# Attention scores as four products over 64 rows side by side, keys in two blocks, copies and statistics reordered

## The chip, the cores and the metric

The kernel runs on one core of a Trainium2 chip (the chip has eight). The metric is the device time of one execution in microseconds (us), the median of several executions. Engines are called by the names that the profile uses: PE (TensorE, matrix products; PEld is its weight load), DVE (VectorE), ACT (ScalarE), POOL (GpSimd) and SP (SyncE, which issues most transfers).

## The reference

32 images with 16 patches of 768 values and 32 text tokens each become 48 tokens of 192 values per image, 1536 tokens in all. One attention layer with 12 heads of 16 values follows, and then a mixture of 8 experts with two experts per token. Cut to what the change touches:

```python
q = rope(X @ Wq + bq); k = rope(X @ Wk + bk); v = X @ Wv + bv      # X: layernorm of (32, 48, 192)
scores = einsum('bqhd,bkhd->bhqk', qh, kh) / sqrt(16)              # 12 heads of 16, causal
weights = softmax(where(causal, scores, -inf))
h = h + einsum('bhqk,bkhd->bqhd', weights, vh).reshape(B, S, D) @ Wo + bo
...
# then: layernorm, 2 of 8 experts per token (capacity 480), silu(g) * u, down product, weighted sum
```

## The kernel before

The kernel is written engine by engine: each engine has its own list of instructions in program order, and semaphores order the engines against each other. Nothing plans the order at build time; it is the order of the loops in the text.

The tokens lie in 12 tiles of 128 (tile t) and in 16 pairs of images of 96 tokens (pair j). A group is three tiles or four pairs. The attention stage is one loop, `for j in range(NPAIR + 2)`, that is written once in each engine's list. Turn j of it works on several pairs at once, so that the steps of one pair are spread over three turns. On PE a turn holds, in this order:

- `values(j-2)`: 12 products of the turned probabilities with the values
- `v_product(j-1)`: the value projection
- `scores(j)`: the causal mask is put into PSUM (`sc[0]`) by products with an identity, and the scores are added to it
- `turn_probs(j-1)`: six transposes of the probabilities into `sc[1]`
- `qk_product(t)` for the tile that `MULTIPLIED` names
- `turn_attention(j-2)`, `turn_qk(t)` (by `TURNED`: keys, then queries, into the same two banks `sc[1]`), `project(t)` (by `PROJECTED`), `turn_x(t)` (by `X_TURNED`), `positions` (by `ROUTED`)

DVE's turn holds `divide(j-2)`, `residual`, `shift(j)` (maximum and difference of the scores), `norm2`, `route`, `statistics` (by `STATISTICS`), `norm1` (by `X_TURNED`), `rotate` and `assign`. ACT's turn holds `copy_v`, `copy_probs`, `exponent(j)`, `copy_attention`, then `copy_x`, `copy_k` and `copy_q`. In turns of `MULTIPLIED`, `copy_attention` stands behind `exponent`. POOL's turn holds the scatters, `power2`, `rstd` (with `STATISTICS`), `rotated` (by `MULTIPLIED`) and `weights`.

A pair's queries lie in `qT` in three blocks of 128 rows, four heads to a block, each head in a strip of 32 rows of which 16 are zero. `kbd` holds four copies of the keys, copy i filled in rows 32i to 32i+31 alone and zero elsewhere (POOL zeroes it once at the start, and `copy_k` fills the strips with four copies of 32 rows). A product of 128 rows with 4 x 48 columns thus gives the scores of four heads.
After the loop come three late tiles, the gathering of the experts' rows and the eight experts, from about 155 us to the end, in which PE is busy throughout.

Of the kernel before, what the change touches and what calls it, by code (L numbers as in the profile page):

```python
# [15 lines left out]
P = 128  # L16
# [6 lines left out]
D = 192  # L23
# [24 lines left out]
ORDER = [0, 2, 4, 6, 1, 3, 5, 7, 8, 10, 9, 11]  # L48
# [71 lines left out]
def build(nc, patches, hinit, posb, tokb, tokw, wqkg, wv, wo, wot, gate, w13, w2, normw,  # L120
          rope, mask, small, order, ident, places, out):
    slots = nc.dram_tensor("slots", (E * CAP, ROW), F32, kind="Internal").ap()
    with ExitStack() as ctx:
# [53 lines left out]
        keys = sb("keys", [P, max(4 * 4 * GTOK, E * CC * ROW)])  # L177
        kbd = keys[:, 0:4 * 4 * GTOK].rearrange("p (a b j k) -> p a b j k", a=2, b=2, j=4)
# [12 lines left out]
        kk = sb("kk", [P, 2 * P])  # L191
# [57 lines left out]
        q_o, k_o = sc[1][:, 0, 0:3 * P], sc[1][:, 1, 0:2 * P]  # L249
# [18 lines left out]
        s_kzero = sem("keys_zeroed"); s_zeroed = sem("rows_zeroed"); s_zero = sem("zero_ready")  # L268
# [128 lines left out]
        def _(pe):  # L397
# [26 lines left out]
            def turn_qk(t):  # L424
                pe.wait_ge(s_k, t + 1)
                if t >= 1:
                    pe.wait_ge(s_kbd, 4 * t)
                for n in range(2):
                    mm = pe.transpose(k_o[:, n * P:(n + 1) * P], kk[:, n * P:(n + 1) * P], ident_sb[:, :])  # L429
# [8 lines left out]
            def v_product(j):  # L438
                pe.wait_ge(s_xT, max([GT] + [t + 1 for i, t in X_TURNED.items() if i <= j]))
# [11 lines left out]
            def scores(j):  # L451
                pe.wait_ge(s_qT, last_tile(j) + 1)
                pe.wait_ge(s_kbd, 4 * (last_tile(j) + 1))
# [4 lines left out]
                causal = maskb_sb[:, :].unsqueeze(1)  # L458
                for lo in (0, HALF):
                    pe.matmul(bank[lo:lo + HALF, 0, :].rearrange("p (g c) -> p g c", g=2)[:, :, 0:4 * S],  # L460
                              identb_sb[:, lo:lo + HALF], causal.to_broadcast([P, 8, S]), start=True, stop=False)
                for lo in (0, HALF):
                    pe.matmul(bank[lo:lo + HALF, 1, 0:4 * S],
                              identb_sb[:, lo:lo + HALF], causal.to_broadcast([P, 4, S]), start=True, stop=False)
                for n in range(3):
                    c0 = (n % 2) * 256
                    for two in range(2):
                        lo, cols = two * HALF, slice(at + two * S, at + (two + 1) * S)
                        mm = pe.matmul(bank[lo:lo + S, n // 2, c0:c0 + 4 * S], qT[:, g, n, cols],  # L469
                                       kbd[:, g, n // 2, :, cols], start=False, stop=(n >= 1))  # L470
                mm.then_inc(s_sc, 1)

            def turn_probs(j):
                pe.wait_ge(s_exp, j + 1)
                for p in range(HEADS // 2):
                    mm = pe.transpose(sc[1][:, p // 3, (p % 3) * P:(p % 3 + 1) * P],  # L476
                                      pr[:, j % 2, 2 * p:2 * p + 2, :].rearrange("p a b -> p (a b)"), ident_sb[:, :])
                    if p % 3 == 2:
                        mm.then_inc(s_pt, 1)

            def values(j):
# [7 lines left out]
                for p in range(HEADS // 2):  # L489
                    for two in range(2):  # L490
                        lo = two * HALF
                        mm = pe.matmul(val_o[lo:lo + HALF, p * w:(p + 1) * w], pT[:, j % 2, p, lo:lo + HALF],  # L492
# [71 lines left out]
            for j in range(NPAIR + 2):  # L564
# [9 lines left out]
                if 1 <= j <= NPAIR:  # L574
                    pe.wait_ge(s_qT, max(t + 1 for i, t in TURNED.items() if i < j))
                    pe.wait_ge(s_kbd, 4 * max(t + 1 for i, t in TURNED.items() if i < j))
# [148 lines left out]
        def _(act):  # L725
# [74 lines left out]
            act.wait_ge(s_kzero, 1)  # L800
# [3 lines left out]
            for j in range(NPAIR + 2):  # L804
# [69 lines left out]
        def _(dve):  # L874
            dve.memset(idle_sb[:, :], 0.0).then_inc(s_idle, 1)
            dve.memset(place_sb[:, :], 0.0).then_inc(s_pre, 1)
            dve.memset(qp[:, :], 0.0)
            dve.memset(xn[:, :, D + 1:2 * P], 0.0)
# [69 lines left out]
            def shift(j):  # L948
                dve.wait_ge(s_sc, j + 1)
                if j >= 1:  # L950
                    dve.wait_ge(s_exp, j)
                both = sc[0][:, :, :].rearrange("p a c -> p (a c)")
                three = both[:, 0:768].rearrange("p (g c) -> p g c", c=256)[:, :, 0:4 * S]
                four = three.rearrange("p g (h k) -> p g h k", k=S)
                dve.tensor_reduce(mx[:, :].rearrange("p (g h) -> p g h", g=3), four, AX.X, ALU.max).then_inc(s_mx, 1)  # L955
# [395 lines left out]
```

## Time and profile before

| | us |
|---|---|
| median of 3 runs | 287.13 (285.71 to 287.72) |
| profiled execution, its own time | 286.62 |
| its span, from the first to the last instruction | 284.7 |
| mean granted PE clock | 0.95 |
| PE busy | 251.3 (88%) |
| DVE busy | 167.9 (59%) |
| ACT busy | 125.0 (44%) |
| POOL busy | 140.0 (49%) |

The profile is of one execution. Its own time is 1.9 us over its span and 0.5 us below the median. The granted clock is a share of 2.4 GHz: 1.00 is 2.4 GHz and 0.50 is 1.2 GHz. A busy time of PE holds the modelled ends of its products, so that it overstates PE's work.

### The profile page before, as it was taken

What the parts mean: (1) busy time and instruction counts of PE and PEld (TensorE: products, weight loads), DVE (VectorE), ACT (ScalarE), POOL (GpSimd) and SP (SyncE); (2) the same over time, 40 slices, a digit from 0 to 9 for tenths busy, and PEclk for the clock granted to TensorE, in tenths of its full rate; (3) what the DMA queues carried; (4) which work ended last, traced back from release to release, by engine and by line L of the source; (5) the groups of instructions that cost most, each with busy time, mean ns of one, the idle gap of its engine ahead of it and who ended that gap; (6) DMA issues with size and microseconds to landing.
All of it is one profiled execution on the core that took longest, in us unless ns stands there. A gap on an engine that the chain in (4) does not pass through costs nothing.

```text
span 284.7 us, 5590 instructions
## 1 busy us (share of the span) xinstructions
PE 251.3 (88%) x2020; PEld 207.2 (73%) x2020; DVE 167.9 (59%) x479; ACT 125.0 (44%) x285; POOL 140.0 (49%) x171
## 2 busy tenths in 40 slices
PE   7889599878899989869699999999999999999930
PEld 2767477656687767657554898989898989899930
DVE  5546427656887787885684258565666566563310
ACT  0233355635666468953243246253544445453100
POOL 7332402352378647837876407380817272736560
PEclk9999959989999999986979999999999999999995
DMA  7951699970000211111259299581827273422231
GB/s 232 301 178 35 146 218 208 217 157 2 0 34 31 68 46 40 54 41 45 76 176 215 67 222 216 92 242 15 229 29 225 30 209 49 81 28 26 26 39 13
DMA packets 27177, 31.01 MB, mean 109 GB/s; under 512 B 3212, under 2 KB 23504, under 8 KB 27151
## 3 DMA queue, kind: packets, MB, share of 16 engines
q1 hardware_dynamic: 19871, 24.61, 33.4%
q0 software_dynamic: 5760, 5.38, 11.4%
q10 hardware_dynamic: 1520, 0.67, 1.0%
q8 instruction: 16, 0.26, 0.4%
q14 instruction: 10, 0.08, 0.1%
HBM read 20.34 MB, written 10.08 MB: 107 GB/s over the span
## 4 chain that ended last, share of the span: by engine, by line
PE 70%; DVE 11%; ACT 6%; issue 5%; DMA 3%; POOL 2%; SPq 0%; POOLq 0%; DVEq 0%; ACTq 0%
PE bank L652 14%; PE scores L469 5%; PE scores L638 5%; PE scores L639 5%; PE scores L632 4%; PE scores L631 4%; PE scores L635 4%; PE bank L492 4%; PE scores L476 3%; PE bank L446 3%; PE bank L618 2%; DMA early<-in_tokw 2%; ACT keys L752 2%; PE bank L421 2%; PE bank L511 2%
## 5 line engine op out<-in xcount | busy, mean ns | idle before, releaser
L1300 POOL DMA_INDIRECT out_rows<-blank,tok x32 | 55.9, 1748 | 61.1 <-DVE blank L1154 51.3
L863 ACT ACTIVATE blank<-scores 128x480 f32<-128x480 f32 (+1 forms) x36 | 19.0, 527 | 62.3 <-PE scores L639 62.3
L652 PE MATMUL bank<-w_sb,blank 128*120 128x192 f32 x256 | 43.3, 326 | 0.3 <-DVE blank L1165 0.3
L652 PEld LDWEIGHTS bank<-w_sb,blank 128*120 128x120 f32 x256 | 41.3, 183 | 0.6 <-issue 0.5
L1165 DVE TENSOR_TENSOR blank<-blank,scores 128x480 f32<-128x480 f32 (+1 forms) x36 | 21.6, 599 | 30.2 <-ACT blank L863 30.2
L1253 POOL DMA_INDIRECT slots<-rows,slot x24 | 25.2, 1050 | 10.7 <-issue 6.9
L631 PE MATMUL scores<-z0h,wah 128*128 128x480 f32 (+1 forms) x72 | 26.9, 374 | 0.0
L638 PE MATMUL scores<-z,wbh 128*128 128x480 f32 (+1 forms) x72 | 25.9, 359 | 0.3 <-DVE z L1144 0.3
L1199 POOL TENSOR_TENSOR kk<-rc,rs 128x192 f32<-128x192 f32 x12 | 7.2, 599 | 37.8 <-DVE rs L944 37.8
L635 PE MATMUL scores<-z0l,wah 128*128 128x480 f32 (+1 forms) x72 | 25.7, 357 | 0.0
L632 PE MATMUL scores<-z0h,wal 128*128 128x480 f32 (+1 forms) x72 | 25.7, 357 | 0.0
L639 PE MATMUL scores<-z,wbl 128*128 128x480 f32 (+1 forms) x72 | 25.6, 356 | 0.0
L1154 DVE SCALAR_TENSOR_TENSOR blank<-bank,keys,blank 120x192 f32<-120x192 f32 x32 | 11.9, 413 | 19.6 <-PE bank L652 19.3
L776 ACT COPY pT<-scores 128x384 f32<-128x384 f32 x32 | 13.8, 482 | 20.4 <-PE scores L476 20.4
L955 DVE TENSOR_REDUCE mx<-scores 128x12 f32<-128x576 f32 x16 | 12.0, 751 | 16.6 <-PE scores L469 16.6
L469 PE MATMUL scores<-keys,qT 128*48 128x192 f32 x192 | 21.3, 363 | 0.0
L752 ACT COPY keys<-scores 32x256 f32<-32x256 f32 x48 | 17.4, 362 | 3.3 <-PE scores L429 2.3
L492 PE MATMUL bank<-vbd,pT 128*64 128x34 f32 x384 | 15.5, 235 | 2.3 <-DVE count L1037 2.3
L492 PEld LDWEIGHTS bank<-vbd,pT 128*64 128x64 f32 x384 | 13.7, 148 | 5.0 <-issue 5.0
L469 PEld LDWEIGHTS scores<-keys,qT 128*48 128x48 f32 x192 | 13.4, 138 | 3.7
L1217 POOL TENSOR_TENSOR dev<-vp,small_sb 128x3 f32<-128x3 f32 x12 | 11.5, 961 | 8.9 <-DVE vp L987 8.8
L638 PEld LDWEIGHTS scores<-z,wbh 128*128 128x128 f32 x72 | 13.6, 189 | 2.5 <-DVE z L1144 0.9
(168 smaller groups left out, 532.8 us busy)
## 6 DMA issues: line engine op xcount, KB each, us to landing
early<-in_w SPq DMA_DIRECT2D x8, 512.0 KB, 4.8
early<-in_w SPq DMA_DIRECT2D x16, 256.0 KB, 6.3
keys<-slots SPq DMA_DIRECT2D x9, 378.8 KB, 9.1
w_sb<-in_w SPq DMA_DIRECT2D x8, 384.0 KB, 3.5
slots<-blank SPq DMA_DIRECT2D x1, 3030.0 KB, 18.6
early<-in_patches SPq DMA_DIRECT2D x4, 384.0 KB, 8.2
h_all<-in_hinit SPq DMA_DIRECT2D x1, 864.0 KB, 6.9
early<-in_tokw SPq DMA_DIRECT2D x1, 576.0 KB, 5.9
```

Source lines behind the costliest of these rows:

```text
L469: mm = pe.matmul(bank[lo:lo + S, n // 2, c0:c0 + 4 * S], qT[:, g, n, cols], kbd[:, g, n // 2, :, cols], start=False, stop=(n >= 1))
L492: mm = pe.matmul(val_o[lo:lo + HALF, p * w:(p + 1) * w], pT[:, j % 2, p, lo:lo + HALF], vbd[:, j % 2, two, p, :, :].rearrange("p a b -> p ...
L631: pe.matmul(o, wah[:, par, cols], z0h[:, par, some], start=True, stop=False)
L632: pe.matmul(o, wal[:, par, cols], z0h[:, par, some], start=False, stop=False)
L635: pe.matmul(o, wah[:, par, cols], z0l[:, par, some], start=False, stop=False)
L638: pe.matmul(o, wbh[:, par, cols], z1[:, par, some], start=False, stop=False)
L639: mm = pe.matmul(o, wbl[:, par, cols], z1[:, par, some], start=False, stop=True)
L652: mm = pe.matmul(o, hT[:, m, c * CR:(c + 1) * CR], w2_sb[:, par, m, :], start=(m == 0), stop=(m == MH - 1))
L752: act.copy(kbd[32 * n:32 * n + 32, g, :, n, lo:lo + P], k_o[32 * n:32 * n + 32, :].rearrange("p (b k) -> p b k", b=2)).then_inc(s_kbd, 1)
L1165: dve.tensor_tensor(hT[:, i % MH, some], sg[:, i % 2, some], up_bank[2 * (i % 2) + 1][:, some], ALU.mult).then_inc(s_hT, 1)
L1253: pool.indirect_dma_start(out=slots, out_offset=bass.IndirectOffsetOnAxis(ap=slot[:, 2 * t + k:2 * t + k + 1], axis=0), in_=rows[:, t, :], ...
L1300: pool.indirect_dma_start(out=out, out_offset=bass.IndirectOffsetOnAxis(ap=tok[:, e, c:c + 1], axis=0), in_=yw[e % 2][:, c, :], in_offset= ...
```

## The change

Four things change together.

1. Scores. `scores(j)` puts the mask into rows 0 to 63 and 64 to 127 with products over 64 rows (four products of 288 columns in place of two of 384 and two of 192). The scores are products over 64 rows with 2 x 48 columns: per block of four heads two images times two halves of rows, so twelve products of 96 columns in place of six of 192. The upper half of the rows writes to bank 0 of `sc[0]`, the lower half to bank 1. Four neighbouring products use four different quarters of the array.
2. Keys. `kbd` has two copies in place of four. POOL's `rotated` writes the keys into four blocks of 128 columns of a wider `kk`, with zeros between (set once by DVE); `turn_qk` turns four blocks in place of two, zeros with them; `copy_k` is one copy of 128 x 512 in place of four of 32 x 256. The zeroing of `kbd` by POOL is gone.
3. Smaller shapes: probabilities are turned from 112 rows, `copy_probs` copies 336 columns in place of 384, `values` and `divide` leave out the 16 unused rows.
4. Order. `copy_k` and `copy_q` come ahead of `copy_x`. `statistics` of groups 2 and 3 move from turns 4 and 7 to turns 3 and 5 (POOL's `rstd` with them). Tile 3's `norm1` and `turn_x` move from the end of turn 1 into turn 2 (DVE ahead of `shift(2)`, PE where `qk_product(3)` stood), and `qk_product(3)` goes to the end of turn 2, ahead of `turn_x(4)`. The order of the heads (`ORDER`) follows the new layout.

```diff
-X_TURNED = {j - 1: t for j, t in MULTIPLIED.items() if t >= GT}
+X_TURNED = {j - 1: (t,) for j, t in MULTIPLIED.items() if t > GT}
+X_TURNED[2] = (3, 4)
-STATISTICS = {1: 1, 4: 2, 7: 3}
+STATISTICS = {1: 1, 3: 2, 5: 3}
...
-        kbd = keys[:, 0:4 * 4 * GTOK].rearrange("p (a b j k) -> p a b j k", a=2, b=2, j=4)
+        kbd = keys[:, 0:8 * GTOK].rearrange("p (g a b k) -> p g a b k", g=2, a=2, b=2)
...
-        kk = sb("kk", [P, 2 * P])
+        kk = sb("kk", [P, 4 * P + HALF])
...
-                for n in range(2):
+                for n in range(4):
                     mm = pe.transpose(k_o[:, n * P:(n + 1) * P], kk[:, n * P:(n + 1) * P], ident_sb[:, :])
...
+                halves = (slice(0, HALF), slice(HALF, P))
+                for r, half in enumerate(halves):
+                    causal = maskb_sb[half, :].unsqueeze(1).to_broadcast([HALF, HEADS // 2, S])
+                    for lo in (0, HALF):
+                        pe.matmul(bank[lo:lo + HALF, r, 0:HEADS // 2 * S], identb_sb[half, half], causal, start=True, stop=False)
                 for n in range(3):
-                    c0 = (n % 2) * 256
                     for two in range(2):
                         lo, cols = two * HALF, slice(at + two * S, at + (two + 1) * S)
-                        mm = pe.matmul(bank[lo:lo + S, n // 2, c0:c0 + 4 * S], qT[:, g, n, cols],
-                                       kbd[:, g, n // 2, :, cols], start=False, stop=(n >= 1))
-                mm.then_inc(s_sc, 1)
+                        for r, half in enumerate(halves):
+                            mm = pe.matmul(bank[lo:lo + S, r, 2 * n * S:2 * (n + 1) * S], qT[half, g, n, cols],
+                                           kbd[half, g, n // 2, :, cols], start=False, stop=(n == 2))
+                            if n == 2 and two == 1:
+                                mm.then_inc(s_sc, 1)
...
-                if j in MULTIPLIED:
+                if j == 2:
+                    pe.wait_ge(s_v, 2 * j)
+                    turn_x(3)
+                elif j in MULTIPLIED:
                     qk_product(MULTIPLIED[j])
...
+                if j == 2:
+                    qk_product(3)
                 if j in X_TURNED:
                     pe.wait_ge(s_v, 2 * j)
-                    turn_x(X_TURNED[j])
+                    turn_x(X_TURNED[j][-1])
...
-                for n in range(4):
-                    act.copy(kbd[32 * n:32 * n + 32, g, :, n, lo:lo + P],
-                             k_o[32 * n:32 * n + 32, :].rearrange("p (b k) -> p b k", b=2)).then_inc(s_kbd, 1)
+                act.copy(kbd[:, g, :, :, lo:lo + P], k_o.rearrange("p (a b k) -> p a b k", a=2, b=2)).then_inc(s_kbd, 1)
...
-                if j in X_TURNED:
-                    copy_x(X_TURNED[j])
                 if j in TURNED:
                     copy_k(TURNED[j])
                     copy_q(TURNED[j])
+                for t in X_TURNED.get(j, ()):
+                    copy_x(t)
...
+            dve.memset(kk[:, :], 0.0)
...
+                if j == 2:
+                    norm1(3)
                 if j < NPAIR:
                     shift(j)
...
-            pool.memset(keys[:, 0:4 * 4 * GTOK], 0.0).then_inc(s_kzero, 1)
...
-                pool.tensor_tensor(kk[:, 0:D], rc[:, D:2 * D], rs[:, D:2 * D], ALU.add)
-                pool.tensor_tensor(kk[:, D:2 * P], rc[:, D + D0:2 * D], rs[:, D + D0:2 * D], ALU.add).then_inc(s_k, 1)
+                pool.tensor_tensor(blocks(0), apart(rc), apart(rs), ALU.add)
+                pool.tensor_tensor(blocks(1), twice(rc), twice(rs), ALU.add).then_inc(s_k, 1)
```

## Rows read from the trace of the kernel before

**Rows 1.** The page, part 4: shares of the chain that ended last, by engine.

```profile
PE 70%; DVE 11%; ACT 6%; issue 5%; DMA 3%; POOL 2%; SPq 0%; POOLq 0%; DVEq 0%; ACTq 0%
```

**Rows 2.** Stretches: turns 2 to 7, 9, 10, 15; busy (x instructions) PE PEld DVE ACT POOL, clock.

```profile
35.99:43.75 7.76, 7.76 (x72) 5.84 (x71) 2.70 (x7) 4.50 (x12) 0.00 (x0) 0.65 0.94 218
43.75:50.37 6.62, 6.62 (x80) 5.25 (x79) 4.52 (x12) 2.98 (x8) 1.93 (x5) 1.00 0.91 214
50.37:59.50 9.13, 7.00 (x80) 5.16 (x79) 5.58 (x22) 4.59 (x12) 3.58 (x7) 1.00 1.00 207
59.50:68.73 9.23, 8.35 (x80) 6.07 (x79) 5.97 (x21) 4.50 (x12) 2.99 (x7) 0.82 0.31 68
68.73:77.13 8.40, 6.47 (x85) 4.86 (x85) 6.28 (x26) 5.56 (x15) 2.60 (x7) 1.00 0.00 0
77.13:83.55 6.42, 6.39 (x77) 5.16 (x77) 5.12 (x19) 4.72 (x14) 4.48 (x11) 1.00 0.02 5
...
89.43:96.05 6.62, 6.21 (x76) 4.71 (x75) 5.09 (x18) 4.53 (x12) 4.98 (x8) 1.00 0.15 50
96.05:103.50 7.45, 6.28 (x85) 4.91 (x85) 6.20 (x26) 3.80 (x10) 2.64 (x7) 1.00 0.25 81
...
127.26:135.45 8.19, 7.59 (x68) 6.13 (x68) 5.17 (x11) 2.80 (x7) 6.20 (x8) 0.62 0.11 40
```

**Rows 3.** Timeline of PE in turn 3: start, length, line, tiles, shapes, count.

```profile
43.75 0.89 PE L492 MATMUL bank<-vbd,pT 128*64 128x34 f32 x24
...
45.15 0.34 PE L460 MATMUL scores<-maskb_sb,identb_sb 128*64 128x384 bf16 x2
...
45.40 1.15 PE L469 MATMUL scores<-keys,qT 128*48 128x192 f32 x12
...
46.48 0.88 PE L476 MATMUL scores<-ident_sb,pr 128*128 128x128 f32 x6
...
47.19 0.82 PE L421 MATMUL bank<-wqkg_sb,xT 128*128 128x392 f32 x2
...
48.70 0.38 PE L429 MATMUL scores<-ident_sb,kk 128*128 128x128 f32 x2
```

**Rows 4.** ACT's copies by shape, 24 to 146 us: busy us, mean ns.

```profile
L752 ACT COPY keys<-scores 32x256 f32<-32x256 f32 x44 | 15.9, 362 | 0.8
...
L746 ACT COPY qT<-scores 128x384 f32<-128x384 f32 x11 | 5.3, 479 | 0.3
...
L741 ACT COPY xT<-bank 128x256 f32<-128x256 f32 x9 | 3.4, 372 | 12.2 <-PE bank L413 12.2
```

**Rows 5.** Waits of PE, 24 to 142 us: total us, times, longest.

```profile
PE bank L413 <- issue: 4.4, 4, 2.6
PE scores L460 <- ACT qT L746: 3.6, 4, 1.0
...
PE bank L492 <- DVE count L1037: 2.3, 3, 0.8
PE bank L527 <- DVE hots L1020: 1.6, 1, 1.6
```

**Rows 6.** Timeline: turn_x(3) on PE; statistics and norm1(6) of turn 4 on DVE.

```profile
35.40 0.66 PE L413 MATMUL bank<-ident_sb,xn 128*128 128x128 f32 x2 [2.59 <-issue]
...
55.75 0.87 DVE L907 BATCH_NORM_STATS2 stats<-h_all 128x6 f32<-128x192 f32 x3
...
58.68 0.38 DVE L924 TENSOR_SCALAR xn<-h_all,mv,dev 128x192 f32<-128x192 f32 x1 [1.51 <-POOL dev L1191]
```

**Rows 7.** Timeline of turn 9 (from 89.43): shift, exponent, projection.

```profile
92.39 0.74 DVE L955 TENSOR_REDUCE mx<-scores 128x12 f32<-128x576 f32 x1
...
93.96 0.68 ACT L768 ACTIVATE pr<-sm 128x576 f32<-128x576 f32 x1 [0.31 <-DVE sm L957]
...
94.95 0.61 PE L511 MATMUL bank<-wo_sb,oT 128*128 128x200 f32 x2 [0.41 <-ACT oT L782]
```

**Rows 8.** Timeline, first microseconds: POOL's zeroing of the keys.

```profile
0.72 5.22 POOL L1186 MEMSET keys<- 128x6144 f32 x1 [0.29 <-POOLq L1340]
```

More of the change, by code:

```diff
@@ L174, in build @@
         zero_sb = blank[0:CR, 0:CC * ROW].rearrange("p (c r) -> p c r", r=ROW)
-        keys = sb("keys", [P, max(4 * 4 * GTOK, E * CC * ROW)])
-        kbd = keys[:, 0:4 * 4 * GTOK].rearrange("p (a b j k) -> p a b j k", a=2, b=2, j=4)
+        keys = sb("keys", [P, max(8 * GTOK, E * CC * ROW)])
+        kbd = keys[:, 0:8 * GTOK].rearrange("p (g a b k) -> p g a b k", g=2, a=2, b=2)
         zs = keys[0:CR, 0:E * CC * ROW].rearrange("p (e c r) -> p e c r", e=E, c=CC)
@@ L438, in v_product @@
             def v_product(j):
-                pe.wait_ge(s_xT, max([GT] + [t + 1 for i, t in X_TURNED.items() if i <= j]))
+                pe.wait_ge(s_xT, max([GT] + [t[-1] + 1 for i, t in X_TURNED.items() if i <= j]))
                 if j >= 1:
@@ L475, in turn_probs @@
                 for p in range(HEADS // 2):
[L476 to L477 removed]
+                    mm = pe.transpose(sc[1][:, p // 3, (p % 3) * P:(p % 3) * P + HALF + S],
+                                      pr[0:HALF + S, j % 2, 2 * p:2 * p + 2, :].rearrange("p a b -> p (a b)"),
+                                      ident_sb[0:HALF + S, 0:HALF + S])
                     if p % 3 == 2:
@@ L490, in values @@
                     for two in range(2):
-                        lo = two * HALF
-                        mm = pe.matmul(val_o[lo:lo + HALF, p * w:(p + 1) * w], pT[:, j % 2, p, lo:lo + HALF],
+                        some = slice(two * HALF, (HALF, HALF + S)[two])
+                        mm = pe.matmul(val_o[some, p * w:(p + 1) * w], pT[:, j % 2, p, some],
                                        vbd[:, j % 2, two, p, :, :].rearrange("p a b -> p (a b)"), start=True, stop=True)
@@ L575, in _ @@
                     pe.wait_ge(s_qT, max(t + 1 for i, t in TURNED.items() if i < j))
-                    pe.wait_ge(s_kbd, 4 * max(t + 1 for i, t in TURNED.items() if i < j))
+                    pe.wait_ge(s_kbd, max(t + 1 for i, t in TURNED.items() if i < j))
                     turn_probs(j - 1)
-                if j in MULTIPLIED:
+                if j == 2:
+                    pe.wait_ge(s_v, 2 * j)
+                    turn_x(3)
+                elif j in MULTIPLIED:
                     qk_product(MULTIPLIED[j])
@@ L799, in _ @@
             copy_x(1)
-            act.wait_ge(s_kzero, 1)
             copy_k(0)
@@ L948, in shift @@
             def shift(j):
-                dve.wait_ge(s_sc, j + 1)
+                dve.wait_ge(s_sc, 2 * (j + 1))
                 if j >= 1:
                     dve.wait_ge(s_exp, j)
[L952 to L955, printed above, removed]
+                four = sc[0][:, :, 0:HEADS // 2 * S].rearrange("p g (h k) -> p g h k", k=S)
+                dve.tensor_reduce(mx[:, :].rearrange("p (g h) -> p g h", g=2), four, AX.X, ALU.max).then_inc(s_mx, 1)
                 dve.wait_ge(s_mx, j + 1)
-                dve.tensor_tensor(sm[:, :].rearrange("p (g h k) -> p g h k", g=3, k=S), four,
-                                  mx[:, :].rearrange("p (g h) -> p g h", g=3).unsqueeze(3).to_broadcast([P, 3, 4, S]),
+                dve.tensor_tensor(sm[:, :].rearrange("p (g h k) -> p g h k", g=2, k=S), four,
+                                  mx[:, :].rearrange("p (g h) -> p g h", g=2).unsqueeze(3).to_broadcast([P, 2, HEADS // 2, S]),
                                   ALU.subtract).then_inc(s_sh, 1)
@@ L962, in divide @@
                 dve.wait_ge(s_pv, j + 1)
-                o4 = val_o.rearrange("p (h d) -> p h d", h=HEADS)
-                dve.reciprocal(rden[:, :], o4[:, :, HD]).then_inc(s_den, 1)
+                used = slice(0, HALF + S)
+                o4 = val_o[used, :].rearrange("p (h d) -> p h d", h=HEADS)
+                dve.reciprocal(rden[used, :], o4[:, :, HD]).then_inc(s_den, 1)
                 dve.wait_ge(s_den, j + 1)
@@ L1118, in _ @@
                 if j in X_TURNED:
-                    norm1(X_TURNED[j])
+                    norm1(X_TURNED[j][-1])
                 if j in MULTIPLIED:
@@ L1198, in rotated, with blocks, apart, twice @@
                     pool.wait_ge(s_kt, t)
-                pool.tensor_tensor(kk[:, 0:D], rc[:, D:2 * D], rs[:, D:2 * D], ALU.add)
-                pool.tensor_tensor(kk[:, D:2 * P], rc[:, D + D0:2 * D], rs[:, D + D0:2 * D], ALU.add).then_inc(s_k, 1)
+                def blocks(a):
+                    x = kk[:, 2 * P * a:2 * P * a + 320].rearrange("p (b x) -> p b x", b=2)
+                    return x[:, :, 0:P].rearrange("p b (c d) -> p b c d", c=2)[:, :, :, 0:32]
+                def apart(x):
+                    return x[:, D:D + D0].rearrange("p (c b d) -> p b c d", c=2, b=2)
+                def twice(x):
+                    return x[:, D + D0:2 * D].rearrange("p (b d) -> p b d", b=2).unsqueeze(2).to_broadcast([P, 2, 2, 32])
+                pool.tensor_tensor(blocks(0), apart(rc), apart(rs), ALU.add)
+                pool.tensor_tensor(blocks(1), twice(rc), twice(rs), ALU.add).then_inc(s_k, 1)
                 if t >= 1:
```

25 lines of the change are left out of this document (9 added, 16 removed).

## The prediction

> **What bounds the kernel now.** I read the chain that ended last first [rows 1]: 70% of it is PE. Most of that is the experts, which the change does not touch, so what counts is the attention loop. For it I read stretches from one `values` to the next, one per turn [rows 2]. The reader should see two kinds of turn. In turns 3 and 7 PE is busy all the time (6.62 of 6.62 us, 6.39 of 6.42): these get shorter with PE's work. In turns 4, 5 and 6 a turn lasts 8.4 to 9.2 us: PE is stopped, or runs at half clock (0.82 granted on average in turn 5, 0.65 in turn 2, 0.62 in turn 15; the levels are 1.2 and 2.4 GHz). Turns 9 and 10 lie between: 6.62 and 7.45 us with PE busy 6.2.
>
> PE's waits [rows 5] name the stops. `turn_x` waits 4.4 us in four places, 2.59 of them in turn 1 [rows 6], behind statistics on DVE, `rstd` on POOL and `norm1` on DVE. The mask product of `scores` waits 3.6 us in four places (turns 1, 4, 5, 6) for ACT's `copy_q`, which stands behind `copy_x` and four `copy_k`. The routing turns wait for DVE (2.3 and 1.6 us).
>
> What sets turn 9 is the chain of DVE and ACT [rows 7]: the turn begins at 89.43, `shift` starts 2.96 us later (behind `divide` and `residual`), `exponent` 4.53 later, and `project` starts 5.52 later, having waited for `copy_attention`, which stands behind `exponent`. From there to the next turn it is 1.1 us. None of this gets shorter with PE's products.
>
> **The scores, S.** From the mask's start to the first transposes it is 1.33 us (45.15 to 46.48 [rows 3]). The products run in pairs already: six transposes of 128 columns take 0.71 us (46.48 to 47.19), so that a float32 column costs some 0.85 ns with the first start left out, and at that rate twelve products of 192 columns would take 1.96 us; they have 1.08 (45.40 to 46.48). So the two images, in different column halves, run side by side: six rounds of 0.163 us, 0.98, and 0.10 is left for the change from half-width to full-width products. The mask takes 0.25.
> - All four quarters abreast: the mask 0.125, six rounds of half the columns 0.49, the 0.10 as before and another 0.10, because the product over 64 rows is a new shape behind `v_product`: 0.82. S = 0.51 saved.
> - Row halves one after the other: mask 0.25, scores 0.98, changes 0.20: S = -0.10.
> - Bound by the number of products: 24 products of `values` end within 0.89 us [rows 3], 0.037 each; 24 of them with mask and changes come to 1.22. S = 0.11.
>
> No row shows products over different row halves. I take S = 0.50: the nearest row is the score products' own, where column halves run fully abreast, and a quarter differs from that only in the rows. The Trainium skill, TensorE: Matmul & The Clock Gate, section "Measured speedup vs the span model", gives 3.07 times for four row tiles; by that two halves would give about 1.5 times (an estimate), and S would be 0.35.
>
> **Other prices.** Four `copy_k` of 0.362 are 1.45 us. Copies of 256 and 384 columns take 0.372 and 0.479 [rows 4], so 512 columns take about 0.59: 0.86 less per tile on ACT. Two more transposes of keys cost PE 0.22 per tile (128 columns at 0.85 ns, 0.11 each). Probabilities from 112 rows save at most 16/128 of six transposes, 0.08. A turn bound by PE that turns a key tile thus saves 0.50 - 0.22 + 0.08 = 0.36. POOL's two additions for `kk` move 256 elements before and after: nothing either way (the ends are a few tenths on POOL, which waits for DVE's `rotate`). POOL's zeroing [rows 8] ends at 5.9 us, while everything still waits for the first transfers; DVE's new zeroing of `kk` lies in the same time. If that cover were gone it would cost half a microsecond.
>
> **Turns 0 to 3.** Up to `values(0)` at 35.99 the change takes away: two sets of scores (1.0), the 1.0 us wait for `copy_q` in turn 1, the wait of 2.59 and the half-clock `turn_x(3)` behind it (0.6), less 0.3 for key transposes. Turn 2 begins about 31.1. But the wait goes somewhere. Tile 3's statistics still need the patch tokens placed and 2.93 us from their start to `norm1` (58.68 - 55.75 [rows 6]), so `norm1(3)` ends near 34.3, at most 1 us earlier than now. It now stands ahead of `shift(2)` on DVE. Behind it come `shift(2)`, `exponent(2)` and `copy_attention(0)` (2.56 us from shift to oT, by 94.95 - 92.39 [rows 7]), then `copy_x(3)` (0.37 [rows 4]), and `qk_product(3)` waits for that: 37.2. PE has done `turn_x(3)` at 34.6 and stands for some 2.5 us. That is as long as the stop that it replaces, behind which the clock was low. At half clock `qk_product(3)` and `turn_x(4)` take 3.3 us, turn 3 begins at 40.6 in place of 43.75 and takes 6.9: turn 4 begins 2.9 us earlier than now. At full clock it would be 5.1. I take 3.0.
>
> **Turns 4 to 16.**
> - Turn 4 (9.13): ACT's wait goes (`copy_k`, `copy_q` early and short), the wait for `norm1(6)` goes (its statistics are a turn earlier, in a turn where DVE is busy 4.52 us of 6.62 [rows 2]), and what is late next is turn 9's chain: 6.65. Gain 2.5.
> - Turn 5 (9.23, partly at half clock because of turn 4's stop): the same chain, with the statistics of group 3 now on DVE ahead of `norm1(7)`, 1.4 us: 7.0. Gain 2.2.
> - Turn 6 (8.40): then bound by DVE as turn 10 is (7.45). Gain 0.95.
> - Turns 7, 8, 11, 12, 13: bound by PE (in 8, 12 and 13 with ACT's copies of the probabilities, which start earlier with it): 0.36 each, 1.8.
> - Turns 9, 10, 14: DVE's chain; nothing. PE merely waits longer.
> - Turn 15 (8.19 at clock 0.62): S is twice as large at half clock. Gain 1.1.
> - Behind the loop: gathering the rows needs POOL's last scatters, which do not get faster; I give back 0.3.
>
> Sum: 3.0 + 2.5 + 2.2 + 0.95 + 1.8 + 1.1 - 0.3 = 11.25.
>
> **The clock.** Turn 15's low clock came behind a stop of 1.6 us (`positions` waiting for `hots` [rows 5]). In turns 6 and 10 PE will stop in the same places for about 1.8 and 1.5 us together, where it now had 0.8 beside smaller stops and the clock held. Should it fall, turn 7 or 11 runs its first products at half speed: `values`, `v_product` and scores take some 2 us more. I count one such spell: -2.0. That leaves 9.25: 286.6 - 9.25 = 277.4 for the profiled execution, and with the median 0.5 above it 277.9; between this and the 275.9 without a spell I say **277**.
>
> **Rivals.**
> - The row halves do not run abreast, or the count of products binds. Price: 0.4 to 0.6 in about nine PE-bound turns and twice that in turn 15, 4 to 6 us. Nothing speaks for it but the absence of rows; against it speaks the pairing of column halves. 281 to 283. Chance 0.17. The Trainium skill, on the same page, section "Step-by-step: what each phase is for", states about 62 ns per product where the sequencer decodes each; by it 24 products would take 1.5 us and the scores would get slower. The 0.037 us per product in `values` speaks against it.
> - The clock does not fall where I expect it, neither in turn 2 nor later. For: stops of 0.8 to 1.0 us in turns 4 and 6 left it at 1.00 [rows 2, 5]. 271 to 273. Chance 0.13.
> - Slower: the low clock becomes the rule. Six turns (4, 5, 6, 9, 10, 14) are bound by DVE, and PE, with less to do, stands longer in each. If each stop brings a spell like turn 15's (8.19 against some 5.6 us for its work, 2.6), that is 15.6 us against a gain of 11.25: 291. It decides from about five spells on. Against it: turn 9 and 10 hold 1.00 with PE idle in both. Chance 0.03.
> - The gain in the loop is lost behind it: POOL's scatters and the gathering of rows set when the experts start. 3 us given back in place of 0.3: 280. Chance 0.05.
>
> **How the numbers follow.** The forecast has 0.62. Its own range, 274 to 280, comes from S between 0.35 and 0.51, none to two spells, and 3 to 5 us in turns 2 and 3. With the first two rivals the range is 271.5 to 282.5. One per cent, 2.9 us, is about what a measurement can tell from no change: faster (below 284.3) 0.93, same 0.04, slower 0.03.
>
> **What would show it.** In the profile after: score products starting in fours, mask to transposes 0.8 us (else S was wrong); no wait of the mask product for `copy_q`; `copy_k` near 0.59 us; PE waiting some 2.5 us in turn 2 for `copy_x(3)`; turns 4 and 5 near 6.7 and 7.0, 9 and 10 unchanged; clock below 1 behind turn 2 and behind 6 or 10. The prediction is wrong if turns 9 and 10 shrink too (then PE, not DVE's chain, bound them), or if the clock behaves otherwise.

## The result and the profile after

| | before | after |
|---|---|---|
| median (lowest to highest), 4 runs each | 287.43 (285.71 to 287.78) | 277.30 (275.79 to 280.95) |
| ratio, 95% interval | | 0.964 [0.956, 0.972] |
| second time, beside other runs of before | 285.29 (284.83 to 286.34), 7 runs | 278.38 (276.07 to 279.97), 4 runs |
| its ratio | | 0.978 [0.974, 0.982] |

The change saves 7 to 10 us. The two intervals just miss each other: before lies within 285 to 288 us here, the changed kernel is spread over 276 to 281. The ratios here and below leave out runs more than 1.5% above the fastest of their kernel (280.95 is one), the medians keep them. The first profiled execution of the changed kernel (280.95 us) ran at half clock from 117.9 to 141.8 us, that is from turn 15 to behind the loop; the rows below are of its second profile (276.07 us, span 274.3), which has the same order and lines, and which is the fastest of its four runs. The difference between the two profiled executions, which the account of the prediction goes by, is thus 286.62 - 276.07 = 10.55 us, at the upper end of what the medians show.

Stretches by turn (turns 2 to 7, 9, 10, 11, 15, 16), to be laid beside [rows 2]: start and end, length, then busy us (instructions) of PE, PEld, DVE, ACT, POOL, granted clock, DMA share, GB/s.

```profile
30.76:38.19 7.43, 5.54 (x85) 4.02 (x85) 3.65 (x13) 3.48 (x10) 1.34 (x1) 0.95 0.67 146
38.19:45.56 7.37, 7.37 (x94) 6.20 (x94) 5.14 (x18) 3.68 (x9) 2.34 (x5) 0.82 0.95 222
45.56:52.14 6.58, 6.43 (x95) 5.12 (x94) 5.37 (x20) 3.55 (x9) 3.37 (x8) 1.00 0.93 225
52.14:59.00 6.86, 6.61 (x94) 5.05 (x94) 5.68 (x23) 3.54 (x9) 3.08 (x7) 1.00 0.99 202
59.00:67.18 8.18, 6.20 (x99) 4.92 (x99) 6.88 (x29) 4.03 (x11) 3.71 (x8) 1.00 0.49 107
67.18:74.64 7.46, 7.46 (x91) 6.09 (x91) 4.64 (x14) 3.39 (x8) 5.46 (x12) 0.77 0.06 22
80.13:86.70 6.57, 5.85 (x87) 4.47 (x86) 5.09 (x18) 3.16 (x9) 3.37 (x5) 1.00 0.09 32
86.70:94.14 7.44, 5.95 (x99) 4.79 (x99) 6.18 (x26) 4.02 (x11) 2.68 (x7) 1.00 0.25 81
94.14:101.62 7.48, 7.47 (x92) 5.96 (x92) 4.65 (x14) 3.32 (x9) 5.33 (x12) 0.77 0.09 29
118.09:124.09 6.00, 5.59 (x80) 4.47 (x80) 5.08 (x11) 2.79 (x7) 4.44 (x6) 0.72 0.06 20
124.09:128.43 4.34, 3.46 (x55) 2.96 (x55) 2.87 (x14) 1.64 (x5) 3.30 (x4) 1.00 0.25 89
```

Turns 4 and 5 took 9.13 and 9.23 and take 6.58 and 6.86. Turns 9 and 10 (6.62, 7.45 before) have not moved, although PE is 0.3 us less busy in each: DVE's chain sets them. Turns 3, 7, 11 and 15 run at 0.72 to 0.82 of the clock; turns 7 and 11 had 1.00 before and are now longer than then (6.42 and 6.40). Turns 8, 12 and 13, not shown, went from 5.87, 5.65, 5.38 to 5.49, 5.27, 4.77.

PE in turn 9, for [rows 3]:

```profile
80.13 0.89 PE L493 MATMUL bank<-vbd,pT 128*64 128x34 f32 x24
81.04 0.87 PE L447 MATMUL bank<-wv_sb,xT 128*48 128x96 f32 x16
81.84 0.32 PE L463 MATMUL scores<-maskb_sb,identb_sb 64*64 64x288 bf16 x4
81.99 0.67 PE L468 MATMUL scores<-keys,qT 64*48 64x96 f32 x24
82.58 0.79 PE L476 MATMUL scores<-ident_sb,pr 112*128 112x112 f32 x6
```

The mask starts at 81.84 and the transposes at 82.58: 0.74 us, where it was 1.33. Taken apart, the records start in fours within 10 ns (81.987, 81.990, 81.994, 81.997), and the next four 83 ns later.

PE's waits, 24 to 142 us, for [rows 5]: total us, times, longest; and ACT's copies by shape for [rows 4].

```profile
PE bank L512 <- ACT oT L786: 3.2, 6, 0.9
PE bank L528 <- DVE hots L1023: 2.3, 1, 2.3
PE bank L493 <- DVE count L1040: 2.2, 3, 0.8
PE bank L422 <- ACT xT L747: 1.9, 1, 1.9
PE bank L414 <- issue: 1.3, 2, 0.7
...
PE bank L493 <- issue: 0.5, 1, 0.5
```

```profile
L757 ACT COPY keys<-scores 128x512 f32<-128x512 f32 x11 | 6.4, 583 | 0.6 <-PE scores L430 0.2
L752 ACT COPY qT<-scores 128x384 f32<-128x384 f32 x11 | 5.4, 487 | 0.0
```

The mask product's 3.6 us of waits for `copy_q` are gone, `turn_x` waits 1.3 in place of 4.4. New are the 1.9 us for `copy_x(3)` and 0.5 us "issue" inside `values` (PE stands there and waits for nothing that the profile shows); the wait for `hots` in turn 14 grew from 1.6 to 2.3, as PE comes earlier to it and turn 14 is no shorter. For [rows 6] and [rows 7], DVE ahead of `turn_x(6)` (turn 4) and the chain of turn 9:

```profile
48.53 0.74 DVE L957 TENSOR_REDUCE mx<-scores 128x12 f32<-128x576 f32 x1
49.30 0.76 DVE L959 TENSOR_TENSOR sm<-scores,mx 128x576 f32<-128x576 f32 x1
49.98 0.37 DVE L928 TENSOR_SCALAR xn<-h_all,mv,dev 128x192 f32<-128x192 f32 x1
...
83.10 0.74 DVE L957 TENSOR_REDUCE mx<-scores 128x12 f32<-128x576 f32 x1
...
84.67 0.68 ACT L772 ACTIVATE pr<-sm 128x576 f32<-128x576 f32 x1 [0.70 <-DVE sm L959]
...
85.61 0.60 PE L512 MATMUL bank<-wo_sb,oT 128*128 128x200 f32 x2 [0.70 <-ACT oT L786]
```

`norm1(6)` starts straight behind `shift(4)`: no statistics and no `rstd` stand ahead of it. In turn 9 `shift`, `exponent` and `project` start 2.97, 4.54 and 5.48 us after the turn's start; before it was 2.96, 4.53 and 5.52. PE only waits longer for them.

### The profile page after: what moved, and what is told of

The parts are those of the page before. It is cut to its first block, busy times and chain, and to the rows that moved or that the text cites. A ratio compares the mean times of both kernels' runs of the same rounds, so it can differ in the third digit from the quotient of the medians.

```text
span 279.1 us, 5985 instructions
## 1 busy us (share of the span) xinstructions
PE 248.4 (89%) x2236; PEld 209.3 (75%) x2236; DVE 167.5 (60%) x480; ACT 112.5 (40%) x249; POOL 134.5 (48%) x170
## 3 DMA queue, kind: packets, MB, share of 16 engines
q0 software_dynamic: 5760, 5.38, 11.7%
HBM read 20.34 MB, written 10.08 MB: 109 GB/s over the span
## 4 chain that ended last, share of the span: by engine, by line
PE 67%; DVE 15%; issue 5%; DMA 4%; ACT 3%; POOL 3%; SPq 0%; POOLq 0%; DVEq 0%; ACTq 0%
PE bank L658 14%; PE bank L493 5%; PE scores L644 5%; PE scores L645 5%; PE scores L637 5%; PE scores L638 5%; PE scores L641 5%; PE bank L447 3%; PE bank L512 2%; DMA early<-in_tokw 2%; PE scores L476 2%; PE bank L711 2%; PE bank L624 2%; PE bank L405 2%; DVE mx L957 2%
## 5 line engine op out<-in xcount | busy, mean ns | idle before, releaser
L765 ACT COPY vbd<-bank 48x192 f32<-48x192 f32 x32 | 10.3, 321 | 23.2 <-PE bank L447 22.9
L493 PE MATMUL bank<-vbd,pT 128*48 128x34 f32 (+1 forms) x384 | 16.8, 237 | 2.8 <-DVE count L1040 2.3
L493 PEld LDWEIGHTS bank<-vbd,pT 128*48 128x48 f32 (+1 forms) x384 | 14.8, 149 | 5.8 <-issue 5.8
L447 PE MATMUL bank<-wv_sb,xT 65*48 65x96 f32 (+1 forms) x256 | 17.6, 275 | 0.0
L1213 POOL TENSOR_TENSOR kk<-rc,rs 128x128 f32<-128x128 f32 x12 | 5.5, 462 | 25.0 <-DVE rs L948 25.0
L1231 POOL TENSOR_TENSOR dev<-vp,small_sb 128x3 f32<-128x3 f32 x12 | 11.5, 961 | 12.3 <-DVE vp L990 10.0
L780 ACT COPY pT<-scores 128x336 f32<-128x336 f32 x32 | 12.8, 441 | 10.3 <-PE scores L476 10.0
L772 ACT ACTIVATE pr<-sm 128x576 f32<-128x576 f32 x16 | 11.0, 684 | 11.1 <-DVE sm L959 11.1
```

Of the source, the lines that this page charges most:

```text
L447: mm = pe.matmul(v_o[odd * HALF:odd * HALF + S, two * D // 2:(two + 1) * D // 2], xT[0:(P, D1 + 1)[n], n, g, lo + two * S:lo + (two + 1) * S],
L493: mm = pe.matmul(val_o[some, p * w:(p + 1) * w], pT[:, j % 2, p, some], vbd[:, j % 2, two, p, :, :].rearrange("p a b -> p (a b)"), start=T ...
```

## The experiments

Theory 1: the gain is the sum of stops that the order and the short `copy_k` take away, and of about 0.4 us per PE-bound turn from scores that run four abreast; turns set by DVE gain nothing; the low clock behind PE's remaining stops takes some of it back. Rivals: one of the two halves gives it all; the row halves do not run abreast; the clock alone makes the difference.

**a0_same.** The changed kernel again, without an edit.

> The changed kernel once more, unchanged, timed beside the kernel before. All theories: 276 to 279 us. What is asked is which of the features of its first profile come again. If the 0.5 to 0.75 us stop inside the products of `values` in turn 6 belongs to the program, turn 6 is 8.1 to 8.3 us again; if it was chance, about 7.5. If the spell of low clock over turns 15, 16 and 17 (24 us long there) belongs to the program, those turns last 7.8, 6.6 us again with a clock near 0.5; else turn 15 takes some 6.

278.38 us (276.07 to 279.97). The stop inside `values` came again at the same product (turn 6: 8.18 us), so it belongs to the program. The long low clock over turns 15 to 17 did not.

**order_only, scores_only.** Before with part 4 alone; the changed kernel with part 4 undone (the order of the heads stays with the layout in both).

```diff
 order_only, against before
+X_TURNED[2] = (3, 4)
...
+STATISTICS = {1: 1, 3: 2, 5: 3}
...       and the lines for j == 2, and copy_x behind copy_k and copy_q
 scores_only, against after
-X_TURNED[2] = (3, 4)
...
+STATISTICS = {1: 1, 4: 2, 7: 3}
...       and the lines for j == 2, and copy_x ahead of copy_k and copy_q
```

> The kernel before with part 4 alone (copy_k and copy_q ahead of copy_x, statistics in turns 3 and 5, tile 3 in turn 2); scores, keys and shapes as before. Theory 1 (the gain is the sum of stops taken away by the order and of about 0.4 us per PE-bound turn from the products): the stops of turns 1, 4, 5 and 6 go in part, since four copy_k still take 1.45 us; turns 4 and 5 about 7.0 to 7.4, turn 8, 11, 12 as before; 281 to 283 us, 4 to 6 us below the kernel before. Rival A (the products abreast and the short copy_k give nearly all): 285 to 287. Rival B (the order gives nearly all): 277 to 279.

> The changed kernel with the order of the kernel before (part 4 undone); scores, keys and shapes are the new ones. Theory 1: turns 7, 8, 11, 12, 13 gain 0.36 each, turn 15 about 1, turns 0 and 1 about 1, the wait of the mask product for copy_q falls from 1.0 to some 0.2 in turns 1, 4, 5, 6, while the stops before turn_x(3) and turn_x(6) stay: 280 to 283 us. Rival A (products and copy_k give nearly all): 277 to 279. Rival B (the order gives nearly all): 285 to 287. If the two parts add up, the gains of this kernel and of order_only make 10 us together.

281.21 us (278.24 to 281.80), ratio 0.983 [0.977, 0.989], and 279.37 (278.33 to 281.28), 0.978 [0.975, 0.981]: 4.1 and 5.9 us below before. order_only lies where Theory 1 had it, turns 4 and 5 too (7.03 and 7.16; turns 8, 11 and 12 stay at 5.88, 6.40 and 5.66), and above the 277 to 279 and below the 285 to 287 of the rivals: neither half gives it all. scores_only came out below the 280 to 283 of Theory 1 and just above the 277 to 279 of Rival A, so that by itself it does not tell these two apart. The two gains add up to 10.0, against 6.9 for both together in the same comparison and 10.1 in the first; with a spread of 4 us in the changed kernel that is as near as it can be told. In order_only the mask product still waits 1.3 us for `copy_q`, in scores_only no longer: the order alone does not do away with a `copy_k` of 1.45 us, the short copy does. scores_only has a turn 4 of 10.08 us. Its PE rows there:

```profile
51.71 0.49 PE L429 MATMUL scores<-ident_sb,kk 128*128 128x128 f32 x3
54.69 0.37 PE L429 MATMUL scores<-ident_sb,kk 128*128 128x128 f32 x1 [2.49 <-issue]
```

PE stands for 2.49 us between the third and the fourth transpose of one loop, where no semaphore is waited for. It looks like the stop in turn 6 of the changed kernel.

**undo_copies, undo_tile3, undo_stats.** The changed kernel with one reorder undone each.

```diff
 undo_copies: in the loop of ACT
+                for t in X_TURNED.get(j, ()): copy_x(t)
                 if j in TURNED: copy_k(TURNED[j]); copy_q(TURNED[j])
-                for t in X_TURNED.get(j, ()): copy_x(t)
 undo_tile3
-X_TURNED[2] = (3, 4)      and the lines for j == 2 on PE and DVE
 undo_stats
-STATISTICS = {1: 1, 3: 2, 5: 3}
+STATISTICS = {1: 1, 4: 2, 7: 3}
```

> The changed kernel with copy_x ahead of copy_k and copy_q again. Theory 1: copy_k is one short copy now, so the mask product of `scores` waits only 0.1 to 0.4 us for copy_q in turns 1, 4, 5 and 6 in place of 1.0; some 1 us in all at most, which the spells of clock hide: 277 to 279.5 us. Rival (the order of the copies is what took the 3.6 us of waits away): the wait is 0.8 to 1.0 again in each, 279.5 to 281.

> The changed kernel with tile 3 back at the end of turn 1 (norm1, turn_x and qk_product of tile 3 where they were). Theory 1: the stop of 2.6 us before turn_x(3) in turn 1 comes back, the wait of 1.9 us for copy_x(3) in turn 2 goes, turn 2 takes some 6.3 in place of 7.4; a spell of low clock follows the stop in turn 2 or 3 just the same. So the reorder of tile 3 only moves a stop: turn 4 begins 0.5 to 2 us later than in the changed kernel, 278 to 280 us. Rival (the reorder of tile 3 gains what the forecast said, about 3 us): 280 to 282.

> The changed kernel with the statistics of groups 2 and 3 back in turns 4 and 7. Theory 1: turn_x(6) in turn 4 waits 1.2 to 1.5 us for norm1(6) behind the statistics and rstd, turn 4 takes 7.7 to 8.0 in place of 6.57, and a spell of low clock may follow in turn 5 (7.5 to 8 in place of 6.86); turn 6 in return 7.4 in place of 8.2, since its stop moves. 278 to 280 us. Rival (the statistics have room anyway): turns 4 and 5 stay at 6.6 and 6.9, 276 to 279.

undo_copies: 275.85 us (275.31 to 280.35), no wait of the mask product at all, turns 4 and 5 6.58 and 6.87. Behind a short `copy_k` the order of the copies is worth nothing, less than either theory had: the wait for `copy_q` that the prediction lists went with the short copy.

undo_tile3: 279.67 us (278.84 to 281.73). The stop of 2.6 us in turn 1 is back, turn 2 takes 6.29, and turn 4 begins at 47.49 in place of 45.56. So moving tile 3 turns a stop of 2.6 into one of 1.9 and gains 1.8 us (the first mask product is at 23.20 here and at 23.09 in the changed kernel), the upper end of Theory 1. The whole time is no clean price for it: turn 4 takes 9.79 us, with a stop of 2.2 put down to "issue", while turns 6, 7 and 11 (7.44, 5.91, 5.91) are shorter than in the changed kernel.

undo_stats: 280.21 us (277.26 to 284.69), too wide a spread to tell anything by the whole time. `turn_x(6)` waits 1.4 us, as expected, and turn 4 takes 8.17, a little more than the 7.7 to 8.0 expected: the statistics had no room there. Turn 5 stayed short (6.57), and turn 6 takes 10.2, with a stop of 1.6 us inside `values`, where 7.4 was expected.

**halves_apart, one_half.** The row halves' loop outermost; and all products on rows 0 to 63 (this one with the fillers of the next experiment, for a steady clock; its second half gives the first half's scores once more).

```diff
 halves_apart
+                for r, half in enumerate(halves):
                     for n in range(3):
                         for two in range(2):
-                        for r, half in enumerate(halves):
 one_half
-                halves = (slice(0, HALF), slice(HALF, P))
+                halves = (slice(0, HALF), slice(0, HALF))
```

> The changed kernel with the loop over the row halves outermost in `scores`: the same 28 products, but neighbours share a row half, so that only the two images stand side by side. Theory 1 (the four quarters run abreast): the score products take 0.9 to 1.0 us in place of 0.60 to 0.66, mask to first transposes about 1.2; the PE-bound turns 8, 11, 12, 13 (5.49, 5.27 or 5.9, 5.27, 4.77 in the changed kernel) get 0.4 to 0.5 longer, turns 9, 10 and 14 (6.57, 7.44, 6.43) stay as they are, the whole 2 to 4 us longer: 279.5 to 282. Rival (the row halves give nothing, what shortened the scores is the pairing of images and the smaller products): the same turns as the changed kernel, 276 to 279.

> The kernel with the fillers (clock steady through most of the loop), in which all mask and score products read rows 0 to 63 of their operands: the products of the second half give the first half's scores once more, so the attention result is another one, with the same instructions and sizes. No two row halves can then run side by side. Theory 1: score products 0.98 us and mask 0.25 to 0.3 in place of 0.59 and 0.15, mask to first transposes 1.25 to 1.4 in place of 0.74; the PE-bound turns 8, 11, 12, 13 and 15 (5.48, 5.91, 5.26, 4.77, 4.74 with the fillers) get 0.5 to 0.6 longer each, turns 9, 10 and 14 (6.57, 7.44, 6.44) stay. The whole 276 to 278 in place of 273.8. Rival (halves abreast are not what made the scores shorter): turns and time as with the fillers, 273 to 275.

halves_apart gave 277.83 us (274.13 to 281.63): no difference that can be told, the rival's 276 to 279, and the PE-bound turns 8, 12, 13 got only 0.21 longer (5.70, 5.47, 4.98). PE in its turn 9, and in one_half's:

```profile
83.94 0.32 PE L463 MATMUL scores<-maskb_sb,identb_sb 64*64 64x288 bf16 x4
84.08 0.88 PE L468 MATMUL scores<-keys,qT 64*48 64x96 f32 x24
84.89 0.80 PE L476 MATMUL scores<-ident_sb,pr 112*128 112x112 f32 x6
```

```profile
82.61 0.43 PE L467 MATMUL scores<-maskb_sb,identb_sb 64*64 64x288 bf16 x4
82.88 1.19 PE L472 MATMUL scores<-keys,qT 64*48 64x96 f32 x24
84.00 0.79 PE L480 MATMUL scores<-ident_sb,pr 112*128 112x112 f32 x6
```

From first score product to first transpose it is 0.59 us with neighbours in four quarters, 0.81 with the halves apart, 1.12 with one half alone. My edit did not keep the halves apart: single records show the first products of the second half starting at 84.262, between rounds of the first half (84.249, 84.332), so they ran beside them (the two chains of twelve records are told apart by their last ones, which raise the semaphore, at 84.500 and 84.718). one_half settles it: 279.35 us (277.92 to 281.84), ratio 0.976 against 0.959 with the fillers alone; turns 8, 11, 12, 13 and 15 take 6.14, 6.56, 5.92, 5.42, 5.40 in place of 5.48, 5.91, 5.26, 4.77, 4.74: 0.65 more each, a little more than the 0.5 to 0.6 expected, and the whole is above the 276 to 278 expected. Turns 9, 10 and 14 take 0.07 to 0.16 more. The rival of halves that do not run abreast has fallen: that they do is worth some 5 us (an estimate: 0.017, the difference of the two ratios, of 286 us). What the shorter `copy_k` and the smaller shapes give without it was not taken apart.

**filler, before_filler.** Products of zeros that nobody reads, where PE stands: in the changed kernel (8 ahead of `qk_product(3)`, 9 ahead of `positions` in turn 14, 2 ahead of `turn_x` in turns 6 and 10), and in the kernel before (11 ahead of `turn_x(3)`, 5 ahead of `turn_x(6)`, 6 in turn 14).

```diff
+            def fill(n, bank):
+                for _ in range(n):
+                    pe.matmul(bank[:, 0:512], idle_sb[:, 0:P], idle_sb[:, :], start=True, stop=True)
...
                 if j == 2:
+                    pe.wait_ge(s_rot, 3)
+                    fill(8, b4)
                     qk_product(3)
...
```

> The changed kernel with products of zeros that nobody reads (bf16, 128x512) put into PE's list where it stands: 8 in turn 2 before qk_product(3), 9 in turn 14 before positions, 2 before turn_x in turns 6 and 10. They add no work to the result. Theory 1 with the clock as in the forecast (each stop of PE of about 2 us brings a spell at half clock behind it): the clock stays at 1.00 in turns 2, 3, 14 and 15; turn 2 gets about 1.5 us shorter, turn 15 about 1.5; 272 to 275 us. Rival (the clock falls for something other than PE standing, or PE's stops are only replaced by the fillers' own time): 277 to 279, with the same spells of low clock.

> The kernel before with products of zeros in its own stops: 11 ahead of turn_x(3) in turn 1, 5 ahead of turn_x(6) in turn 4, 6 ahead of positions in turn 14. It asks whether the low clock that followed the stops was part of what the change removed. Theory 1: the spells in turn 2 (0.65 granted) and turn 15 (0.62) go, turn 2 takes 6.4 to 6.6 in place of 7.76, turn 15 some 6.3 in place of 8.2: 281.5 to 284 us, so that the change is worth 8 to 10 us at a steady clock too. Rival (the change's gain is mostly the clock's): 277 to 280.

filler: 273.76 us (273.25 to 274.75), 0.959 [0.957, 0.962]. Its turns 2, 3, 7, 11, 15 and a stretch behind the loop:

```profile
31.48:38.57 7.09, 6.91 (x93) 4.66 (x92) 3.46 (x12) 3.49 (x10) 1.34 (x1) 1.00 0.80 176
38.57:44.73 6.16, 6.16 (x94) 5.10 (x93) 5.25 (x19) 3.69 (x9) 2.34 (x5) 1.00 0.94 227
66.51:72.42 5.91, 5.91 (x91) 4.80 (x91) 4.66 (x14) 3.24 (x8) 4.30 (x11) 1.00 0.02 4
91.92:97.83 5.91, 5.91 (x92) 4.80 (x92) 4.64 (x14) 3.25 (x9) 4.45 (x11) 1.00 0.03 9
114.30:119.04 4.74, 4.07 (x81) 3.36 (x81) 4.57 (x11) 2.77 (x7) 3.42 (x5) 1.00 0.02 5
128.00:142.00 14.00, 10.11 (x37) 5.91 (x35) 6.12 (x32) 3.40 (x11) 8.94 (x17) 0.83 0.81 214
```

The clock is 1.00 in each, and turns 3, 7, 11 and 15 are 1.21, 1.55, 1.57 and 1.26 us shorter: 5.6 us that the low clock had cost. So the low clock comes of PE's stops, if not of every one (turn 7 kept 1.00 in undo_tile3 without fillers), and products that do nothing keep it away: in all five profiles with fillers it holds 1.00 in turns 2 to 15. The four runs of filler lie within 1.5 us, but those of the other kernels with fillers are spread over 3 to 5 us, so where the spread comes from stays open. How much of the 5.6 us reaches the end is not settled either. The medians of this round differ by 4.6 us (278.38 and 273.76). In the two profiles the first product of the experts comes at the same time (142.15 and 142.10), since PE now meets another wait behind the loop, 1.0 us in the changed kernel, with a low clock beside it (0.83 in the last row):

```profile
PE bank L733 <- ACT blank L865: 3.9, 1, 3.9
```

ACT waits there for the gathered rows, they for POOL's last six scatters (1.3 to 1.7 us apart). before_filler: 284.15 us (10 runs, 283.07 to 287.50), turn 2 6.33 and turn 15 5.38 at clock 1.00. That is 2.0 us below before by the medians, with a ratio of 0.996 [0.991, 1.000] that cannot be told from no change; at a steady clock the change is worth about 10 (284.15 and 273.76), so the gain is not the clock's.

**filler_later, filler_turn9.** The fillers, and the first four loads of expert weights held back, until the write of the first six tiles is issued (85 us) or until `values` of turn 9 (76 us).

```diff
 filler_later: on SP
-            load_w13(0); load_w13(1); load_w2(0); load_w2(1)
...
             residual(0, 6)
+            load_w13(0); load_w13(1); load_w2(0); load_w2(1)
 filler_turn9: on SP
+            sp.wait_ge(s_pv, 8)
             load_w13(0); load_w13(1); load_w2(0); load_w2(1)
```

> The kernel with the fillers, and the first four loads of expert weights (3 MB, which keep the 16 DMA engines busy until 62 us) put behind the write of the first six tiles, some 88 us, when DMA is nearly idle. What is asked is the stop of 0.5 to 0.75 us inside `values` of turn 6, where no semaphore stands. If PE waits there for its own instructions (a packet of 16 KB of queue q8 that stands behind the loads), the stop goes: turn 6 takes 7.4 to 7.6 in place of 8.35, the whole 273 or below. If it is something else, turn 6 stays at 8.2 to 8.4. If the loads come too late for the splitting of weights in turns 11 to 14, ACT stands there and the kernel loses: 275 to 278.

> The kernel with the fillers, the first four loads of expert weights held until the values product of turn 9 (76 us), so that they run in turns 9 and 10, where DVE sets the pace and PE has 0.7 to 1 us to spare. If late instruction packets behind these loads are what stopped PE in turn 6 (and for 0.28 us in turn 12 when the loads ran from 85 to 100 us), turn 6 takes 7.45 as there and no later turn gets longer: 270 to 272.5 us, the fastest of all. If the stop comes back in some other turn, 272 to 274.

Turn 6 of filler (8.35, DMA share 0.51) takes 7.44 in filler_later (first row) and 7.46 in filler_turn9 (second), and `values` has no stop in it:

```profile
57.32:64.76 7.44, 6.35 (x100) 4.95 (x101) 6.87 (x29) 4.03 (x11) 3.70 (x8) 1.00 0.01 3
```

```profile
57.49:64.95 7.46, 6.35 (x101) 4.95 (x101) 6.90 (x29) 4.03 (x11) 3.72 (x8) 1.00 0.01 3
```

That the loads bring the stop is shown. That PE waits for its own instructions behind them is read from packets, and was not tested by itself. Queue q8 carries instructions, 16 packets before and 18 after; PE's records (weight loads included) rise from 4248 to 4680 with it and those of no other engine by more than one, so it is PE's. In the second profile of the changed kernel, the DMA view of 57.2 to 58.7 us holds one packet of it among the loads:

```profile
q1 hardware_dynamic: 120, 0.27, 81.5%
q8 instruction: 1, 0.02, 5.5%
```

```profile
60.27 0.32 PE L493 MATMUL bank<-vbd,pT 128*48 128x34 f32 x5 [0.51 <-issue]
```

The packet ends at 58.6, and PE goes on at 60.27. In the first profile a packet ends at 60.6 and PE goes on at 62.19; in scores_only 53.1 and 54.69. In the nine profiles with such a stop it is 1.3 to 1.7 us. When the loads ran from 85 to 98 us (filler_later), a packet ended at 97.1 and PE stood 0.28 us in turn 12, until 98.50; the turn took 5.86 in place of 5.26. In filler_turn9 no stop came back. The Trainium skill, Runtime: NRT & Kernel Launch, section "Instruction fetch mechanics", has instructions fetched in 16 KB blocks by a DMA queue of the engine's own, at a cost that is mostly hidden; the 18 packets of 0.29 MB together agree with the size, and only one of them is followed by such a stop in this profile, which agrees with "mostly"; what one can cost beside busy loads, 0.3 to 2.5 us in these profiles, is no small price.

filler_later: 272.92 us (271.80 to 276.87); filler_turn9: 274.04 (271.42 to 274.46). Neither can be told from filler. filler_turn9 was expected to be the fastest, 270 to 272.5, and is not: the wait for the scattered rows behind the loop grew to 4.2 us, and the first product of the experts comes at 141.54, 0.6 earlier than in filler. In filler_later that wait is 2.2 and the product comes at 139.17, but its runs are spread over 5 us. The medians of all three are below both kernels; filler is the one whose runs lie closest together.

## Why the prediction was right, step by step

- **S.** Forecast 0.82 us from mask to transposes; measured 0.74, S = 0.59. The four quarters run fully abreast, six rounds of 83 ns. The second 0.10 for a change of shape isn't there. The end that was left out, one half after the other at 1.43, came out at 1.39 in one_half. Of the Trainium skill's TensorE: Matmul & The Clock Gate, the estimate from "Measured speedup vs the span model" (S = 0.35) was too low: the measured price of serial row halves, 1.12 against 0.59 us, is 1.9 times. The 62 ns per product of "Step-by-step: what each phase is for" do not show either: four products start within 10 ns.
- **Prices.** `copy_k` 0.583 (0.59 forecast), four transposes of keys in 0.44 (0.44), no wait of the mask product. The PE-bound turns gain 0.38 in turns 8 and 12, 0.61 in turn 13, which turns no keys, and 0.49 in turns 7 and 11 at full clock (6.40 to 5.91), where 0.36 was forecast: 2.35 in place of 1.8.
- **Turns 0 to 3.** Turn 2 begins at 30.76 (31.1). The wait did go to `copy_x(3)`, with 1.9 us in place of 2.5, and the low clock came behind it (0.82 in turn 3). But `qk_product(3)` starts at 36.10, not 37.2, and takes 2.1 us with `turn_x(4)`, mostly at the high clock (0.95 in turn 2), where 3.3 at half clock were forecast: turn 3 begins at 38.19, not 40.6, and takes 7.37, not 6.9. Turn 4 begins 4.8 us earlier than before, 2.9 in the first profile, which came to its first mask product 1.9 us later (24.99; 23.09 here and 23.18 before); forecast 2.9 to 3.0, with 5.1 at full clock.
- **Turns 4 and 5.** 6.58 and 6.86 (6.65, 7.0).
- **Turn 6.** 8.18, forecast 7.45. The step "then bound by DVE as turn 10 is" failed: a stop stands there that goes with the loads (by the packets a wait for instructions). Without it the turn takes 7.44.
- **Turns 9, 10, 14.** 6.57, 7.44, 6.43 against 6.62, 7.45, 6.32: nothing, as forecast.
- **Clock.** One spell of 2.0 us behind turn 6 or 10 was forecast. It came behind both, at 1.6 each: 3.1 us. In the first profile turn 11 took 5.91, so that one spell came there, but a long one behind it (turns 15 and 16: 7.83 and 6.56): which stops bring a spell changes from execution to execution, and the rows do not tell why. Turn 15 kept a low clock (0.72) but less of it: 6.00, a gain of 2.2 where 1.1 was counted.
- **Behind the loop.** The first expert product comes 11.5 us earlier (142.15, 153.61), the end 10.4: 1.0 given back (0.3 forecast). The rival of a gain lost behind the loop became true, in the profile, only with the fillers.

Sum of the profile: 10.55 us, 9.25 forecast. Turn 6 (-0.7), the second spell (-1.1) and the end (-0.7) fell short; the early turns (+1.8, from the clock in turn 2), turn 15 (+1.1) and the PE-bound turns (+0.5) gave more. Turns 4 and 5 add 0.2. The mechanism held, but that the total came so near is in part luck: errors of 2.5 and 3.6 us cancel, and the breakdown is that of the second profile alone; the medians are 277.30 and 278.38.

## What to carry to other kernels

Read which turns an engine really sets before pricing a faster step: half a microsecond of scores was worth 0.4 to 0.6 us in the turns that PE sets, and nothing in the three that DVE sets. Follow each stop that goes to the one that takes its place, and where PE must stand, give it products that do nothing, ahead of the wait: here that brought 5.6 us in four turns of the loop. Then look behind the loop, for the chain (here POOL's scatters) that takes over next: in the profile nothing of the 5.6 us was left at the first product of the experts.

## What the runs showed of the hardware

- In halves_apart products of the second row half start (84.262 and 84.268) ahead of products of the first half that stand before them in the list (84.332 and later): interleaving by hand is worth 0.21 us per turn, not the whole 0.53 that separates four quarters from two.
- PE stood 0.3 to 2.5 us without any semaphore, while or just after large loads held the DMA engines; holding the loads back took the stop away in turn 6.
- Two low-clock turns (7 and 11, 0.77) came behind turns in which PE stood in several short waits (turn 10: 0.8 for `count`, 0.7 for `oT`, 0.7 ahead of `turn_x`). Not in every execution: turn 11 took 5.91 in the first profile. With two fillers ahead of `turn_x` the clock was 1.00 there in all four profiles.
